# Tail of a four-stage transformer kernel: rows normed ahead of the scatter, softmax sums from a column of ones, mask written into PSUM by TensorE, GpSimd left with powers

## What was changed

**Normalisation in the tail.** For the tail's chunks POOL makes only the power (`late_power`). DVE makes veps and shift (`late_veps`, `late_shift`). The list `LATE_NORMS` counts them: post2 of chunks 2 and 3 in both halves, the four chunks of x, and the merged row tile xp.

**Norm, then scatter.** XN's 16 tiles are normed in place after the gather (`norm_x` on ACT with moments on DVE between the steps of the small block), and xp is normed on its own ("rows"). `keep` waits for `x_normed`. The scatter then gives the normed branch, and DVE adds PSUM to X, one instruction a chunk. `post3` is gone.

**Softmax.** PE writes the mask into the four score banks as a bf16 product with the identity, and the scores add to it. Maximum and exponentials read PSUM. v has a ninth column of ones in each head, so the products give the row sums, and the four sums on DVE go. The copies of the transposed probabilities move from ACT to DVE.

**Order.** kept of batch 0 stands on POOL before the post2 powers of chunks 2 and 3, kept of batch 1 behind the masked q. On PE the turning of selection tiles of batch 1 stands behind q, k and v, and the kept products of chunk 0 behind the scores. ACT copies selT of chunks 2 and 3 after the values. Many of the banks change number. One ACT copy, of the mask to bf16, is added before the first attention.

```diff
+            def late_power(name, half, c):
+                t = late_tiles(name, c)
+                pool.wait_ge(sem("late_veps"), late(name, half, c))
+                pool.tensor_tensor(rstd[:, t], veps[:, t], neg_half[:, t], ALU.pow).then_inc(sem("late_rstd"), 1)
...
+            def late_veps(name, half, c):
+                t = late_tiles(name, c)
+                dve.wait_ge(sem("norm_stats_a"), norms_before(name, half, c) + 1)
+                dve.tensor_scalar(veps[:, t], mv[:, t, 1], LN_EPS, None, ALU.add).then_inc(sem("late_veps"), 1)
+            def late_shift(name, half, c):
+                t = late_tiles(name, c)
+                dve.wait_ge(sem("late_rstd"), late(name, half, c))
+                dve.scalar_tensor_tensor(out=shift[:, t], in0=mv[:, t, 0], scalar=-1.0, in1=rstd[:, t],
+                                         op0=ALU.mult, op1=ALU.mult).then_inc(sem("late_shift"), 1)
...
                 if step == "moments":
-                    branch_moments(1, 2)
-                    branch_moments(1, 3)
+                    for c in (2, 3):
+                        branch_moments(1, c)
+                        late_veps("post2", 0, c)
+                    for c in (2, 3):
+                        late_shift("post2", 0, c)
                 elif step == "residual":
-                    residual("post2", 2)
-                    residual("post2", 3)
-                    second_moments("post2", 2)
-                    second_moments("post2", 3)
+                    for c in (2, 3):
+                        residual("post2", c)
+                        second_moments("post2", c)
+                        late_veps("post2", 1, c)
+                    for c in (2, 3):
+                        late_shift("post2", 1, c)
...
+                elif step == "rows":
+                    st = sem("norm_bn_a")
+                    dve.wait_ge(sem("ffn_xp"), 1)
+                    dve.bn_stats(bn[:, 0, :], FF["xp"]).then_inc(st, 1)
...
+                    dve.tensor_scalar(FF["xp"], FF["xp"], mv[:, 0, 0:1], rstd[:, 0:1], ALU.subtract, ALU.mult)\
+                        .then_inc(sem("xp"), 1)
...
             for c in range(CHUNKS):
+                t = slice(TC * c, TC * c + TC)
                 dve.wait_ge(sem("back_ps"), c + 1)
-                moments("post3", 0, c, last_tile)
-            for c in range(CHUNKS):
-                if c < 2:
-                    norm("post3", 0, c, last_tile, TMP)
-                residual("post3", c)
+                dve.tensor_tensor(X[:, t, :], X[:, t, :], bank(LAST_BANK[c]).rearrange("p (t c) -> p t c", t=TC), ALU.add)\
+                    .then_inc(sem("x_added_a"), 1)
...
         dve.wait_ge(sem("s_ps"), c + 1)
-        link(dve.tensor_tensor(f["s"][:, hs], bank(c).rearrange("p (h k) -> p h k", h=4),
-                               f["mask2"].unsqueeze(1).to_broadcast([P, 4, P]), ALU.add))
-        link(dve.tensor_reduce(f["smax"][:, hs], f["s"][:, hs], AX.X, ALU.max, negate=True))
+        link(dve.tensor_reduce(f["smax"][:, hs], bank(c).rearrange("p (h k) -> p h k", h=4), AX.X, ALU.max,
+                               negate=True))
...
     for c in range(4):
-        hs = slice(4 * c, 4 * c + 4)
-        dve.wait_ge(sem("s_exp"), c + 1)
-        link(dve.tensor_reduce(f["sden"][:, hs], f["s"][:, hs], AX.X, ALU.add))
-    link(dve.reciprocal(f["sden"], f["sden"]))
+        dve.wait_ge(sem("pT_ps"), c + 1)
+        dve.tensor_copy(f["pT"][:, 4 * c:4 * c + 4, :], bank(c).rearrange("p (h q) -> p h q", h=4))\
+            .then_inc(sem("pT"), 1)
     dve.wait_ge(sem("o_ps"), 1)
+    link(dve.reciprocal(f["sden"], ps[:, 1, :].rearrange("p (h v) -> p h v", v=32)[:, :, DH]))
...
+    copy_sel(0)
+    copy_sel(1)
+    norm_x(0)
+    copy(f["hT"], ps[:, 7, 0:P], "hT_ps")
...
+    norm_x(1)
+    norm_x(2)
...
     for c in range(4):
         exponentials(c)
-        if c:
-            copy_pT(c - 1)
-    copy_pT(3)
...
+    norm_x(3)
+    copy(f["pv"], bank(0), "oT_ps")
+    copy_sel(2)
+    copy_sel(3)
...
+    def mask(c):
+        pe.matmul(bank(c).rearrange("p (h k) -> p h k", h=4), ident_bf[:, :], f["mask_bf"].unsqueeze(1).to_broadcast([P, 4, P]),
+                  start=True, stop=False, skip_group_check=True)
...
-    turn_sel(1)
+    for c in (0, 2, 3):
+        mask(c)
     pe.wait_ge(sem("rows"), 1)
     pe.transpose(ps[:, 7, 0:P], f["h"], ident[:, :]).then_inc(sem("hT_ps"), 1)
+    mask(1)
...
+    turn_sel(1)
...
+    keep(0)
     for c in range(4):
         pe.wait_ge(sem("s_exp"), c + 1)
...
-    keep(0)
     keep(1)
     pe.wait_ge(sem("rows"), 2)
```

179 lines of the change are left out of this document (107 added, 72 removed).

## What the kernel has to compute

```python
def _L1_ffn_ref(x, w_router, W_qkv, W_out, g1, g2, W1, W2, W3):
    def rmsnorm(x, g):
        return x * jax.lax.rsqrt(jnp.mean(x * x, axis=-1, keepdims=True) + EPS) * g
    Bq, Tq, Dq = x.shape
    scores = x @ w_router
    _, idx = jax.lax.top_k(scores, CAP)
    x_sel = jnp.take_along_axis(x, idx[:, :, None], axis=1)
    h = rmsnorm(x_sel, g1)
    qkv = (h @ W_qkv.T).reshape(Bq, CAP, 3, H, HD)
    q, k, v = jnp.moveaxis(qkv, 2, 0)
    att = jnp.einsum('bqhd,bkhd->bhqk', q, k) / math.sqrt(HD)
    mask = jnp.triu(jnp.ones((CAP, CAP), bool), 1)
    att = jax.nn.softmax(jnp.where(mask, -jnp.inf, att), axis=-1)
    o = jnp.einsum('bhqk,bhkd->bqhd', att, v).reshape(Bq, CAP, Dq)
    x_attn = o @ W_out.T
    h2 = rmsnorm(x_sel + x_attn, g2)
    x_ff = jax.nn.silu(h2 @ W1.T) * (h2 @ W2.T) @ W3.T
    x_proc = x_sel + x_attn + x_ff
    return x.at[jnp.arange(Bq)[:, None], idx].set(x_proc)
...
    x = x + _layernorm(_L1_ffn_ref(_layernorm(x, axis=-1), L1_ffn_w_router, L1_ffn_W_qkv, L1_ffn_W_out, L1_ffn_g1, L1_ffn_g2, L1_ffn_W1, L1_ffn_W2, L1_ffn_W3), axis=-1)
```

## Where the time went without the edit

| | us |
|---|---|
| median of 3 runs | 872.44 |
| lowest and highest | 869.64, 872.70 |
| profiled execution, its time | 873.32 |
| profiled execution, span of the core | 871.5 |

### Its profile

The page is one execution under the profiler, slowest core; times in us unless marked ns, Lnnn a source line. Parts: engine busy times, 40 slices in busy tenths (PEclk is TensorE's granted clock), DMA queues, the critical chain, the costliest instruction groups (busy, mean ns, idle before and its releaser), DMA issues.

```text
span 871.5 us, 17680 instructions
## 1 busy us (share of the span) xinstructions
PE 721.6 (83%) x7091; PEld 286.4 (33%) x7097; DVE 690.3 (79%) x1206; ACT 579.2 (66%) x1124; POOL 142.7 (16%) x298
## 2 busy tenths in 40 slices
PE   4958899999999885868677999999999999984474
PEld 4523334433343352433331222222222222323363
DVE  5597787778778645787689999999999999774556
ACT  1232777767776746666654899999989899894031
POOL 6123000000000224133232000000000000114303
PEclk9875999999999977899976999999999999998567
DMA  9690011101100000000741010110101000000001
GB/s 279 212 229 27 4 39 39 41 2 39 39 4 3 3 1 0 1 1 1 220 130 52 3 39 3 38 28 14 39 2 39 3 3 3 3 2 0 1 1 49
DMA packets 25550, 35.68 MB, mean 41 GB/s; under 512 B 5705, under 2 KB 12580, under 8 KB 25124
## 3 DMA queue, kind: packets, MB, share of 16 engines
q1 hardware_dynamic: 25468, 34.55, 14.6%
HBM read 20.52 MB, written 14.02 MB: 40 GB/s over the span
## 4 chain that ended last, share of the span: by engine, by line
PE 45%; DVE 34%; ACT 9%; POOL 5%; issue 4%; DMA 2%; SPq 0%; POOLq 0%; ACTq 0%; another core or an unknown queue 0%; DVEq 0%
PE ps L1418 15%; DVE nmax L1070 13%; DVE nmax_far L1070 10%; PE ps L1390 10%; PE ps L1365 6%; ACT probs L808 4%; PE ps L1335 2%; POOL rstd L555 2%; PE ps L1442 1%; ACT OS L797 1%; PE ps L1399 1%; PE ps L1491 1%; DVE bn L967 1%; DMA X<-x_in 1%; PE ps L1433 1%
## 5 line engine op out<-in xcount | busy, mean ns | idle before, releaser
L808 ACT ACTIVATE probs<-ps 128x512 f32<-128x512 f32 (+1 forms) x832 | 437.9, 579 | 125.7 <-PE ps L1390 66.1
L1070 DVE TENSOR_REDUCE nmax<-ps 128x2 f32<-128x1024 f32 (+3 forms) x256 | 283.3, 1118 | 33.1 <-PE ps L1371 22.2
L1418 PE MATMUL ps<-probs,Vx 128*9 128x256 f32 x3328 | 249.7, 376 | 8.9 <-ACT OS L797 7.6
L1070 DVE TENSOR_REDUCE nmax_far<-ps 128x2 f32<-128x1024 f32 (+2 forms) x192 | 207.9, 1083 | 7.5 <-PE ps L1365 6.2
L1365 PE MATMUL ps<-TK,TQ 48*128 48x512 bf16 (+3 forms) x896 | 167.2, 377 | 35.9 <-DVE nmax L1070 17.9
L1390 PE MATMUL ps<-TQ,TK 51*128 51x512 bf16 (+3 forms) x896 | 160.7, 367 | 7.8 <-ACT probs L808 3.8
L1390 PEld LDWEIGHTS ps<-TQ,TK 51*128 51x128 bf16 x896 | 41.3, 93 | 167.3 <-ACT probs L808 149.1
L1418 PEld LDWEIGHTS ps<-probs,Vx 128*9 128x9 f32 x3328 | 51.6, 88 | 126.1 <-issue 62.9
L604 POOL TENSOR_TENSOR nmax<-nmax,zeros 128x16 bf16<-128x16 f32 x32 | 7.0, 220 | 477.8 <-DVE nmax L1076 411.7
L1365 PEld LDWEIGHTS ps<-TK,TQ 48*128 48x128 bf16 x896 | 44.8, 95 | 82.5 <-DVE nmax L1070 41.6
L1371 PE MATMUL ps<-half_bf 64*128 64x128 bf16 x512 | 37.0, 228 | 0.0
(11 more groups left out here) (227 smaller groups left out, 781.5 us busy)
## 6 DMA issues: line engine op xcount, KB each, us to landing
stack<-arena SPq DMA_DIRECT2D x8, 768.0 KB, 4.0
TQ<-stack SPq DMA_DIRECT2D x32, 192.0 KB, 3.6
TK<-stack SPq DMA_DIRECT2D x32, 192.0 KB, 4.4
stack<-arena SPq DMA_DIRECT2D x8, 512.0 KB, 4.5
stack<-arena SPq DMA_DIRECT2D x8, 256.0 KB, 2.5
arena<-down_in SPq DMA_DIRECT2D x1, 1536.0 KB, 7.4
X<-x_in SPq DMA_DIRECT2D x2, 512.0 KB, 6.4
TMP<-rope_in SPq DMA_DIRECT2D x1, 1024.0 KB, 10.6
```

The costliest lines, as they stand in the source:

```text
L808: act.activation(probs[:, s % 2, j, 0:width], ps[:, second_bank(L, n, s, j), 0:width], ACT.Exp, scale=SCALE).then_inc(exps, 1)
L1070: dve.tensor_reduce((nmax, nmax_far)[half][:, par, qt // 4, :, col], ps[:, at:at + 2, 0:plan.keys(jj)], AX.X, ALU.max, negate=True)\
L1418: ins = pe.matmul(ps[32 * j:32 * j + VW, VALUE_BANK, q0:q1], Vx[:, n, kt, j, :], probs[:, s % 2, j, off:off + q1 - q0], start=(first and p ...
```

## Measured

New time over old: 0.9892, so faster.

The changed kernel took 859.58 us (median of five runs, 857.39 to 867.32), the kernel before 869.64 beside it (five runs, 868.62 to 872.70): 0.9892 of the time, 95% interval 0.9859 to 0.9925. A second set of six runs gave 859.31 and 0.9867, interval 0.9837 to 0.9897. The forecast was 863.0 against 872.44, also 0.9892.

A forecast was written before the change was run, and what follows sets the result against it. No engine is full in the tail, so a chain of hand-overs bounds it. Gains less losses summed to 9.65 us: 863.7 from the profiled 873.32, 862.8 from the median 872.44; it said 863.0, range 859.5 to 867.0.

The forecast's parts named there:

- signs of being wrong: Whole tail: wrong if powers start late, ACT's x chunks hold up the first exponentials, or the scatter runs at half clock.
- The end: From the scatter to the span's end: only the last add and its stores remain, 7.1 us gained.
- The row's norm: Ahead of the scatter: the merged rows, one tile, are normed on their own, 1.7 us lost, up to 2.2.
- Rival A: TensorE's clock stays at 1.2 GHz in scores, kept chunk, six products and scatter: 4.7 us more, 867.7; chance 0.08.
- Part 1: Normalisation of chunks 2 and 3 after the last projections: POOL keeps only the power, DVE the small steps; 2.6 us gained.
- Part 2: From the gather to the scores: 0.25 us lost before the normed row h, 0.3 from h to the scores.
- The step's own worry: Gather: moments of x chunks 0 and 1 hide under its 3.60 us; with PE fast they would show by 0.7.
- The turns' charge of 0.3: From h to the scores: PE turns eight selection tiles behind the projections; 0.3 us lost, bounds 0 and 0.7.
- Part 3: Softmax: scores to last exponential 8.4 us instead of 10.0, 1.6 gained; then the reciprocal joins the chain, 0.3 lost.
- Part 4: Second normed row: one kept chunk moved behind the scores, 1.2 us gained; six products perhaps left at 1.2 GHz, 0.3 lost.
- Rival C: Kept batch ahead of POOL's powers stretches to 16.9 us, first power waits 10.5: 873.5, slower than before; chance 0.04.
- Rival B: POOL's powers meet DVE's adds: seven on the chain at 0.56 us each cost 3.9, giving 866.9; chance 0.08.

The follow-up runs named there:

- both kernels filled: Idle identity products put in TensorE's waits of the tail, in the changed kernel (854.83 us, 0.9834) and in the kernel before (865.42 us, 0.9958).

## Afterwards

### Why the prediction was right, step by step

The forecast ratio and the measured one agree to four digits. That is luck. The time itself lies only 0.08 us inside the lower end of the stated range (859.5), as the kernel before ran at 869.64 beside it and not at the 872.44 that the forecast started from, and one of the prediction's own signs of being wrong came true: the scatter ran at about half the clock (0.54).

- **The end** was right: 7.1 forecast; 7.11, 7.16 and, alone, 7.1 measured.
- **The row's norm** was right: 1.7 forecast, 1.75 with both kernels filled. What it does to the clock was not in the sum. The step said 5.41 for the scatter whatever stands ahead; with the wait it measured 6.79. Rival A had this term at 1.8; it came as 1.39, and over seven profiles as 0.7. A's slow scores did not come (4.15, not 7.2).
- **Part 1** had the size (2.6, measured 2.82). Its walk has the new order of VectorE's adds and moments in it but does not tell it apart from the small steps that leave GpSimd: 1.77 is the order's, 1.05 the steps'.
- **Part 2** forecast 0.55 lost. The first profiles show 0.12 lost: 0.19 in the gather itself, 0.05 from h to the scores, and 0.12 gained from the gather's end to h (2.10 became 1.98), where the step charged 0.25. It had seen the kept batch in that gap, but not that the batch held GpSimd's step for the row up by some 0.45 (822.88, with the sum of squares done at 822.33; in the changed kernel the same hand-over takes 0.10). Where the gather is fast the batch holds it up longer, and 0.70 is gained. The step's own worry, that a fast gather would show x's moments by 0.7, came true: from the gather's end to h 1.98 became 2.84. The turns' charge of 0.3 is 0.33 in one profile and nothing in the other.
- **Part 3** is the term that was mis-sized most: 1.6, measured 3.25. The step took the scores at 5.67 and a group of exponentials at 1.2 (with its 4.7 that makes 8.3, not the 8.4 it says); they took 4.15 and 1.06. The mechanism, VectorE's add off the path, was right (2.17 of it). From the last exponential to the attention's product the forecast loss of 0.3 is 0.33 at equal clock; the first profiles hid it under a faster clock.
- **Part 4** gave the moved chunk 1.2 whatever the clock; it is 1.17 at the low clock and zero at the full one. That less work on TensorE could leave the six products at the low clock was foreseen; the price was 0.3 in the sum and 1.1 in the profile (2.89 less the row's 1.75), or 1.5 against the run with the chunk back. If that price is the move's, gain and loss cancel in the first two profiles (1.17 and 1.14).
- **Rival C** was far off: the batch ended at 795.15 and the first power waited 1.59 for VectorE after it. **Rival B** was seen once in the changed kernel: 1.38 for a power beside an add of two SBUF tiles against 1.04, and VectorE's work on chunk 3 hid it.

So the sum landed because errors cancelled: the gain forecast for the softmax was 1.65 too low and for its neighbour 1.3 too low, while the loss to the clock around the row's norm was 2.3 larger than forecast. That the clock is behind the last is shown by filling its waits; why the same wait of 0.38 us left one kernel's scatter at 1.00 and two others' at 0.69 is open, and so is where the clock falls in the mixture-of-experts stage, which moves the time by several us from run to run. The column of ones and the copies on VectorE were not undone alone.

### What to carry to other kernels

A term of a chain that holds matrix products has two prices, one at each clock: read which clock the row had before summing, and be ready for a new wait of TensorE to charge more than its own length, in the products behind it. Such waits can be filled with idle products, sized from start to start, since one too many stands in front of real work. Products moved away from a place where TensorE has little else to do can cost in the same way, as the kept chunk suggests. An edit that moves work to another engine often reorders it as well; undo the two apart before saying which paid.
